# Second batch's frontend moved into the prologue, taps a step later, key scores ahead of values in even steps

**Profiler page.** How to read it: one execution, slowest core, us unless ns; L and a number is a source line. 1 busy time by engine, 2 the same in 40 slices (tenths; PEclk the granted TensorE clock), 3 DMA queues, 4 the chain that set the end, 5 groups by cost and what they waited for, 6 DMA issues and landing times.

```text
span 777.7 us, 12536 instructions
## 1 busy us (share of the span) xinstructions
PE 735.9 (95%) x4272; PEld 605.3 (78%) x4272; DVE 463.1 (60%) x838; ACT 366.1 (47%) x696; POOL 283.7 (36%) x252
## 2 busy tenths in 40 slices
PE   9777999899899989999899999999999999999997
PEld 8664777677677777777667888888788888888886
DVE  3774677867767776867575453635566564536232
ACT  3365566673866757476566333323133333333321
POOL 6776476666667666666452000000000100000000
PEclk9997999999999999999999999999999999999999
DMA  9142233324124232322411300000000000000000
GB/s 274 52 109 63 68 92 70 101 46 131 42 57 118 62 98 56 96 55 53 116 36 49 137 1 1 0 0 1 1 1 0 1 1 1 27 1 27 1 27 28
DMA packets 51784, 40.79 MB, mean 52 GB/s; under 512 B 32400, under 2 KB 40208, under 8 KB 51600
## 3 DMA queue, kind: packets, MB, share of 16 engines
q1 hardware_dynamic: 51584, 39.75, 19.3%
q10 hardware_dynamic: 144, 0.33, 0.1%
HBM read 26.16 MB, written 2.23 MB: 37 GB/s over the span
## 4 chain that ended last, share of the span: by engine, by line
PE 74%; DVE 8%; DMA 6%; issue 4%; SPq 3%; POOL 2%; ACT 2%; DVEq 0%; ACTq 0%; POOLq 0%
PE ps L83 18%; PE ps L84 18%; PE ps L85 17%; PE ps L433 6%; PE ps L416 6%; DMA ctrl_s<-in_ctrl 3%; PE ps L286 3%; DVE Qt L899 3%; PE ps L390 2%; DVE negmax L880 2%; DMA rsum<-usum 1%; PE ps L377 1%; DMA wqb_s<-in_wqb 1%; PE ps L378 1%; SPq L1319 1%
## 5 line engine op out<-in xcount | busy, mean ns | idle before, releaser
L1033 DVE SCALAR_TENSOR_TENSOR htmp<-ps,silu 128x512 f32<-128x512 f32 x64 | 44.3, 692 | 141.7 <-PE ps L85 131.7
L880 DVE TENSOR_REDUCE negmax<-ps 128x4 fp32r<-128x1024 f32 x64 | 78.2, 1221 | 74.7 <-PE ps L390 74.4
L1236 POOL TENSOR_TENSOR mrstd<-mvare,half 128x4 f32<-128x4 f32 x12 | 16.4, 1369 | 266.2 <-DVE mvare L1010 266.2
L619 ACT ACTIVATE H_hi<-htmp 128x512 fp32r<-128x512 f32 x80 | 50.6, 632 | 127.8 <-DVE htmp L1033 127.8
L761 ACT ACTIVATE silu<-ps 128x512 f32<-128x512 f32 x80 | 47.9, 598 | 107.1 <-PE ps L85 107.1
L1196 POOL TENSOR_TENSOR rows_s<-rows_s,sprod 128x768 f32<-128x768 f32 x40 | 73.9, 1847 | 54.4 <-ACT sprod L619 54.4
L668 ACT ACTIVATE E<-ps 128x512 f32<-128x512 f32 x128 | 73.8, 595 | 39.5 <-PE ps L85 33.9
L1147 POOL TENSOR_TENSOR Qt<-Qt,turned 128x512 f32<-128x512 f32 x64 | 83.2, 1299 | 13.2 <-issue 6.5
L899 DVE TENSOR_TENSOR Qt<-ps,cs_s 64x1024 f32<-64x1024 f32 x63 | 77.3, 1228 | 4.5 <-PE ps L378 2.6
L85 PE MATMUL ps<-Wd_hi,H_lo 128*128 128x256 f32 x256 | 72.4, 283 | 0.0
L84 PE MATMUL ps<-Wd_lo,H_hi 128*128 128x256 f32 x256 | 72.4, 283 | 0.0
(11 more groups left out here) (162 smaller groups left out, 1867.0 us busy)
## 6 DMA issues: line engine op xcount, KB each, us to landing
rB<-rdram SPq DMA_DIRECT2D x64, 128.0 KB, 3.0
turned<-Qt SPq DMA_DIRECT2D x126, 64.0 KB, 2.0
basis_s<-in_basis SPq DMA_DIRECT2D x8, 768.0 KB, 4.8
Wn<-rows_s SPq DMA_DIRECT2D x8, 384.0 KB, 3.3
X<-in_x SPq DMA_DIRECT2D x8, 256.0 KB, 3.3
QT_hi<-negmax SPq DMA_DIRECT2D x128, 1.0 KB, 2.0
wo_s<-in_wo SPq DMA_DIRECT2D x4, 512.0 KB, 4.1
out_x<-X SPq DMA_DIRECT2D x4, 512.0 KB, 2.9
```

The costliest lines, as they stand in the source:

```text
L619: return act.activation(dst, src, ACT.Copy, **kw)
L880: dve.tensor_reduce(negmax[:, n % 2, :, :], ps[:, 0:2, :].rearrange("p i (j k) -> p i j k", k=SEQ), AX.X, ALU.max, negate=True).then_inc(m ...
```

**Starting point.**

| what | value |
|---|---|
| time, median of 3 runs | 783.63 us (781.92 to 786.31) |
| profiled execution, its own time | 779.75 us |
| its span in the trace | 777.7 us |
| PE busy | 735.9 us (95%) |
| DVE, ACT, POOL busy | 463.1, 366.1, 283.7 us |
| granted PE clock, 40 to 50 us | 0.83, with PE busy 7.79 us |
| granted PE clock, 60 to 70 us | 0.64, with PE busy 4.47 us |
| granted PE clock, 70 to 80 us | 0.85, with PE busy 10.00 us |

**Reference program.**

```python
def _L0_attn_a_ref(hidden_states, q_a_w, ..., kv_b_w, o_w):      # 16 heads
    q_latent = _layernorm(hidden_states @ q_a_w.T, q_a_ln_w, q_a_ln_b)            # 192 wide
    q_nope = (q_latent @ q_b_w.T).reshape(B, S, N_HEADS, D_NOPE)
    q_rope = (q_latent @ q_rope_w.T).reshape(B, S, N_HEADS, D_ROPE)
    kv_mixed = hidden_states @ kv_a_w.T
    kv_latent, k_rope = (kv_mixed[..., :KV_LORA], kv_mixed[..., KV_LORA:])        # 64 and 64
    kv_latent = _layernorm(kv_latent, kv_a_ln_w, kv_a_ln_b)
    ...                                                       # rope on q_rope, k_rope; k, v from kv_latent
    scores = jnp.einsum('bqhd,bkhd->bhqk', q, k) * scale
    probs = jax.nn.softmax(scores, axis=-1)
    attn = jnp.einsum('bhqk,bkhd->bqhd', probs, v)
    return attn.reshape(B, S, N_HEADS * D_V) @ o_w.T
...
# feed-forward weights: six taps of control points for each row
w = 0.5 * (2.0 * p1 + (p2 - p0) * f + (2.0 * p0 - 5.0 * p1 + 4.0 * p2 - p3) * f2 + (3.0 * p1 - p0 - 3.0 * p2 + p3) * f3)
```

**Change tried.**

- Prologue: the latents of the first batch stand ahead of the folding products of the query weights; the second batch's x is loaded, normed and turned there. Half of a GpSimd subtraction of query weights goes to VectorE. The fourth query takes bank U in place of F.
- Steps 1 to 3: both latents of the second batch come in step 1 (the second one in bank O), and kT and ql are turned in front of step 3's work, ql through bank U.
- Taps: each is a step later, other than in the last batch; the load of the next batch's basis is issued ahead of the store of rows.
- Even steps: key scores stand in front of values and output, exponentials in front of U's copy.
- Later batches: in steps 2, 3 and 6 the splits and latent norms stand at other places; the first latent norm of the batch after next moves from step 7 to step 6.

```diff
...
@@ -243,6 +244,14 @@
         FE_X, FE_Z = 2, 2
         FE_LINKS = FE_X + TT * FE_Z
+        def links(t, dj):
+
+            return FE_LINKS * dj - (FE_X if t.b + dj else 0)
+
+        def tap_step(b, m):
+
+            return m if b == NB - 1 else m + 1
+
         BLOCKS = [(Wg, Wu, Wd, FFN // P, 0, 0), (Cz, Cx, Co, CONV // P, NCH, NCH * FFN // P),
                   (Wg, Wu, Wd, FFN // P, 2 * NCH, NCH * (FFN + CONV) // P)]
         M_ALL = NCH * (2 * FFN + CONV) // P
@@ -259,7 +268,7 @@
         UNITS = [(0, 0), (1, 0), (0, 1), (1, 1), (0, 2), (1, 2), (2, 0), (2, 1), (2, 2), (0, 3), (1, 3), (2, 3)]
         SWB = [5, 4, 5, 4, 5, 4, 0, 5, 4, 3, 5, 4]
-        JB = [(2, 3), (6, 7)]
+        JB = [(2, 3), (4, 7)]
         def unit_views(u):
@@ -326,9 +335,6 @@
             def turn_x(t, dj):
                 t.need(pe, xn_done, 1, dj + 1)
                 t.need(pe, f_lo, 5, 5 * dj)
-                if dj == 1:
-                    pe.wait_ge(rope_mul, LEAD)
-                    pe.wait_ge(qnope_done, LEAD)
                 for k in range(KT):
                     for i in range(TT):
                         c = (k * TT + i) * P
@@ -353,6 +359,8 @@
             def turn_q(t, dj, bank=F):
                 t.need(pe, z_done, 2, 2 * dj + 2)
                 t.need(pe, f_lo, 5, 5 * dj + (4 if bank is F else 3))
+                if bank is U:
+                    pe.wait_ge(u_copied, 1)
                 for i in range(TT):
                     turn(bank[:, i * P:(i + 1) * P], zq[:, i, 0:P])
                     last = turn(bank[0:QK2, SEQ + i * P:SEQ + (i + 1) * P], zq[:, i, P:QL])
@@ -363,11 +371,9 @@
                 idx = dq % PAIRS
                 if idx == 0:
                     t.need(pe, f_lo, 5, 5 * (dq // 8) + (5 if dq else 4))
-                if bank is F:
-                    pe.wait_ge(f_lo, 5)
                 if t.b == 0 and dq in (0, 4):
                     pe.wait_ge(wq_lo, 2 * (dq // 4) + 2)
-                    pe.wait_ge(wqr_lo, dq // 4 + 1)
+                    pe.wait_ge(wqr_lo[dq // 4], dq // 4 + 1)
                 if dq >= LEAD or t.b > 0:
                     t.need(pe, rope_mul, 8, dq)
                     t.need(pe, qnope_done, 8, dq)
@@ -456,12 +462,13 @@
             def step(n):
                 b, s = divmod(n, PAIRS)
                 t = Step(b, b)
-                if n == 1:
-                    turn_x(t, 1)
                 if s == 2 and 1 <= b < NB - 1:
                     turn_k(t, 1)
                 if s == 3 and 1 <= b < NB - 1:
                     turn_q(t, 1)
+                if n == 3:
+                    turn_k(t, 1)
+                    turn_q(t, 1, U)
                 if n + 1 < LAST:
                     row_scores(n + 1, 0)
                     row_scores(n + 1, 1)
@@ -470,21 +477,19 @@
                     key_scores(n, 1)
                 if n + LEAD < LAST:
                     query(t, s + LEAD)
-                if n == 2:
-                    latents(t, 1, 1)
+                if 0 < n < LAST and n % 2 == 0:
+                    key_scores(n, 0)
+                    key_scores(n, 1)
                 if n % 2 == 0 and 0 <= n // 2 - 1 < GROUPS:
                     values(n // 2 - 1)
                 if n % 2 == 0 and 0 <= (n - 6) // 2:
                     output((n - 6) // 2)
-                if 0 < n < LAST:
+                if 0 < n < LAST and n % 2 == 1:
                     key_scores(n, 0)
                     key_scores(n, 1)
-                if n == 3:
-                    turn_k(t, 1)
                 if n == 1:
                     latents(t, 1, 0)
-                if n == 3:
-                    turn_q(t, 1)
+                    latents(t, 1, 1, O)
                 if 2 <= n <= PAIRS // 2 + 1:
                     join_output(n - 2)
                 if s == 4 and b + 2 < NB:
@@ -591,12 +596,12 @@
             pe.wait_ge(ident_loaded, 16)
             turn_x(t0, 0)
             keep_warm(8)
-            join_query(0, 0)
-            join_query(0, 1)
             pe.wait_ge(wa_lo, 1)
             latents(t0, 0, 0)
             latents(t0, 0, 1, S1B)
-            keep_warm(32)
+            join_query(0, 0)
+            join_query(0, 1)
+            keep_warm(20)
             pe.wait_ge(zkn_ones, 1)
             pe.wait_ge(wq_lo, 2)
             turn_q(t0, 0, ST0)
@@ -604,7 +609,9 @@
             keep_warm(8)
             pe.wait_ge(wq_padded, 1)
             for q in range(LEAD):
-                query(t0, q, (Q, ST1, ST0, F)[q])
+                query(t0, q, (Q, ST1, ST0, U)[q])
+                if q == 1:
+                    turn_x(t0, 1)
             for i in range(TT):
                 row_scores(0, i)
             join_query(1, 0)
@@ -706,37 +713,43 @@
             def step(n):
                 b, s = divmod(n, PAIRS)
                 t = Step(b, b)
-                if n == 1:
+                if n == 0:
+                    exps(0, 0)
+                    exps(0, 1)
                     split_x(t, 1)
-                if n == 4:
+                if s == 2 and 1 <= b < NB - 1:
+                    split_k(t, 1)
+                if s == 3 and 1 <= b < NB - 1:
                     split_q(t, 1)
+                if n == 3:
+                    split_k(t, 1)
+                    split_q(t, 1, U)
                 if 3 <= n <= PAIRS // 2 + 2:
                     output_weights(n - 3)
                 if n + 2 < LAST:
                     q_split(n + 2)
                 if s == 5 and b + 2 < NB:
                     split_x(t, 2)
-                if s == 2 and 1 <= b < NB - 1:
-                    split_k(t, 1)
                 if n + LEAD < LAST:
                     q_nope(t, s + LEAD)
-                if s == 3 and 1 <= b < NB - 1:
-                    split_q(t, 1)
-                if n == 0:
-                    x_norm(t, 1)
                 if s == 2 and b >= 1 and b + 2 < NB:
                     x_norm(t, 2)
-                if n % 2 == 0 and s < TAPS and n < LAST:
-                    tap_products(t, s)
+                taps = [m for m in range(TAPS) if n < LAST and tap_step(b, m) == s]
+                for m in taps:
+                    if n % 2 == 0 and s > 0:
+                        tap_products(t, m)
+                if 0 < n < LAST and n % 2 == 0:
+                    exps(n, 0)
+                    exps(n, 1)
                 if n % 2 == 0 and 0 <= n // 2 - 1 < GROUPS:
                     u_copy(n // 2 - 1)
-                if n < LAST:
+                if 0 < n < LAST and n % 2 == 1:
                     exps(n, 0)
                     exps(n, 1)
-                if n % 2 == 1 and s < TAPS and n < LAST:
-                    tap_products(t, s)
+                for m in taps:
+                    if n % 2 == 1 or s == 0:
+                        tap_products(t, m)
                 if n == 3:
-                    split_k(t, 1)
                     x_norm(t, 2)
                 if n == LAST:
                     split_mx(Step(0, 0), 0, 0)
@@ -774,19 +787,21 @@
             copy(Wa[0][:], wa_s[:]).then_inc(wa_hi, 1)
             x_norm(t0, 0)
             split_x(t0, 0)
+            query_weights_rope(0)
             query_weights(0, 0)
             query_weights(0, 1)
-            query_weights_rope(0)
             split_q(t0, 0, ST0, 1)
             split_k(t0, 0, 1)
+            x_norm(t0, 1)
+            q_nope(t0, 0, Q)
             query_weights_rope(1)
-            for q in range(LEAD):
-                if q == 3:
-                    q_split(0)
-                q_nope(t0, q, (Q, ST1, ST0, F)[q])
+            q_nope(t0, 1, ST1)
+            q_nope(t0, 2, ST0)
+            q_split(0)
+            q_nope(t0, 3, U)
             query_weights(1, 0)
+            q_split(1)
             query_weights(1, 1)
-            q_split(1)
             for n in range(LAST + 1):
...
+            def query_weights_rope():
+
+                heads = slice(0, HG)
+                dve.wait_ge(wqr_hi, 1)
+                minus(Wq1[1][:, heads, KVL:P], wqr1_s[:, heads, :], Wq1[0][:, heads, KVL:P])
+                minus(Wq2l[0:QK2, heads, KVL:P], wqr2_s[0:QK2, heads, :], Wq2s[0:QK2, heads, KVL:P]).then_inc(wqr_lo[0], 1)
+
...
@@ -930,50 +957,47 @@
                 more = b + 2 < NB
                 if n + 1 < LAST:
                     q_rest(n + 1)
-                if n == 1:
-                    split_x(t, 1)
-                if n == 2:
-                    z_norm(t, 1, 0)
                 if n + 1 < LAST:
                     maxima(n + 1)
-                if n == 4:
-                    split_q(t, 1)
+                if n == 0:
+                    rope(t, 3, U)
+                    query_weights(1, 0)
+                    query_weights(1, 1)
+                    split_x(t, 1)
                 if s == 5 and more:
                     split_x(t, 2)
-                if n == 0:
-                    x_stats(t, 1)
-                    x_aggregate(t, 1, None)
+                if n == 3:
+                    split_k(t, 1)
+                    split_q(t, 1, U)
```

(102 more changed lines are left out.)

**Forecast.** PE was taken to bound the kernel, so only its idle time could be won: 2.5 + 7 + 2.5 + 9 - 2 = 19 us, from 783.6 to about 765 us, range 755 to 777.

**Outcome.** Change in run time: -1.5%.

| | before | after |
|---|---|---|
| time, median | 784.59 us (781.92 to 786.31, 4 runs) | 772.26 us (771.42 to 773.76, 4 runs) |
| ratio | | 0.9848, 95% interval 0.9814 to 0.9882 |
| profiled execution, its own time | 779.75 us | 771.42 us |
| its span | 777.7 us | 769.2 us |
| granted PE clock, 30 to 80 us | 0.86 | 0.97 |

The kernel became 1.5% faster: 12.3 us by the medians, 8.5 us between the two spans. The kernel before was profiled in an execution faster (779.75 us) than any of its four timed runs, so the traces explain 8.5 us and not all of the 12.3.

The account below looks back on a forecast made before the run.

Parts of the forecast that it names:

- Prologue, 2.5 us: Prologue: the chain from the first batch's latents to the first query starts earlier, no longer behind the folding products; 2.5 us won.
- Second batch's frontend, 7 us of stops and 2.5 us of clock: Second batch's frontend: four PE stops, 11.3 us together, shrink to about 4 us of new waits; clock returns 2.5 us.
- Later batches, 9 us won and 2 us charged: Batches behind: PE's waits for exponentials, the latent norm's bank and rope nearly vanish, 9 us; new key-score order costs 2 us.
- The rival: Even steps: key scores wait for the maxima's DMA, 0.8 us in each of 32, giving 790 us; slower had chance 0.07.
- The 2 us charged for the new order: Later batches: key scores ahead of values keep PE's work but leave the row of maxima less time; 2 us lost.

**Why the prediction was right on the whole and missed in the later batches.**

The prediction gave 765 us (755 to 777) and a faster kernel; the time is 772.3 us, 12.3 us less than before where 18.6 us had been forecast. The direction and the first half of the sum were right. That the time lies in the range in spite of a term that came to next to nothing is owed to the range's width. If a kernel counts as faster only from 2% on, the 1.5% are "same", to which the prediction gave 0.05. The steps of its sum:

- **Prologue, 2.5 us.** Taking the first batch's latents out from behind the folding products was to start the first queries earlier. The row scores of step 1 start at 31.57 us where they started at 33.80: 2.2 us. In the other six traces with this prologue they start at 31.57 to 32.50 us, so 1.3 to 2.2 us were won. Right, and a little high.
- **Second batch's frontend, 7 us of stops and 2.5 us of clock.** PE had stopped for 4.18, 1.60, 3.49 and 2.08 us there. These stops are gone, but new ones came to 6.4 us and not to the 4 us that the prediction left for them, and not in step 3, where it looked for them: 2.09 us in step 0 (VectorE's split of query weights), 3.18 us in step 2 (the value weights' fold, now behind two latent norms on VectorE) and 1.1 us for the rope. So stops gave 5.0 us for 7. The mean granted clock from 30 to 80 us rose from 0.86 to 0.97; the clock has two levels, 1.2 and 2.4 GHz, and it had been low around the long stops. Reckoned as the share of the clock missing times PE's busy time, 4.4 us were lost there before and 1.3 us after (0.83 over 7.45 us busy), 3.1 us won for 2.5. From step 1 to step 8 the kernel gains 8.5 us (47.25 us where it took 55.76), against 9.5 us forecast. Right in mechanism; the size came out nearly right since one part was low and the other high.
- **Later batches, 9 us won and 2 us charged.** This is the step that failed: it booked the removed stops as gained time. The old stops did go: 5.0 us for exponentials behind the basis load, 5.0 us for the latent norm's bank, 3.7 us for the rope. Yet PE's waits from 110 to 450 us are 19.0 us where they were 18.6, and from step 9 to step 63 the kernel takes 307.8 us where it took 307.6. With the new prologue and first steps alone, everything later as before, the kernel took 773.0 us. So this term is not 7 us but 1 to 3 (by the medians 0.8 us, by the ratios to the kernel before 3.1 us), and the noise covers it.
- **The rival**, that even steps' key scores would wait for the maxima's DMA for 0.8 us in each of 32 steps and give 790 us. It did not come in that size, but its mechanism is there: in five even steps, all in the last three batches, the key scores waited 0.41, 0.81, 1.19, 2.21 and 1.77 us for the landing of the maxima's DMA, 6.4 us for the 26 feared. With the old order of key scores and values put back alone these stops went, the same DMA held up step 1 of the batches for 12.5 us where it had been 6.5, and the kernel took 772.5 us, no difference that the runs can tell. The 2 us charged for the new order were thus neither borne out nor refuted.

**The main cause of the measured outcome** is the work ahead of step 9: the second batch's x is normed and turned in the prologue and its latents stand together in step 1, so PE stops for 6.4 us in place of 11.3 in steps 0 to 4 and runs at a higher mean clock. The kernel is 11.8 us ahead at step 9, and with the new prologue and first steps alone it takes 773.0 us against 781.7 us of the kernel before, ratio 0.9887.

**Where the expected gain of the later batches went:**

1. *A removed stop had been covering a full queue.* The row maxima go by a DMA of 1 KB into the query that the key scores read, and at a batch's end it stands in the SP queue behind the issues of basis (768 KB), control points, rows (384 KB) and inverses. In the third batch, from one pair of maxima to the next, the queue needed 6.4 us for ten issues, without a pause, before the change and 6.6 us after it. The two maxima were ready 6.3 us apart before, with PE's stop of 1.00 us for the latent norm's bank between them, and 5.1 us apart after, without it. So the DMA was issued 0.1 us behind its data before and is issued 1.5 us behind them now (over the batches 0.1 to 0.6 us before and 1.0 to 2.8 us after, in the last batch 3.0 and 4.1). Its slow landing is not new: 3.6 to 4.4 us at that place before, up to 4.6 us after, where 2.0 us is the median. Before, it landed 0.1 to 0.9 us ahead of the moment when PE was free for the key scores of a batch's step 1, in all batches but the last, where it came 1.1 us behind it and the exponentials later still; now PE waits for it there in each batch, 6.5 us in all. About what the removed stop of 1.00 us had cost in each batch came back at that place.

   With the front alone changed, and so with the norm's stop, the maxima were 6.3 us apart and their DMA was issued 0.1 to 0.7 us behind them (3.4 us in the last batch). With the norm in its new place it was 1.4 us for the third batch with the taps put back and 1.7 us with the old order of key scores, so neither of these made it late. With the basis loads of the later batches left out the stops at step 1 vanished, the waits from 105 to 410 us were 6.9 us less, part of that in even steps, and the kernel took 766.1 us; the ratios' intervals, 0.9780 to 0.9827 and 0.9814 to 0.9882, just overlap.

   That 2.0 us median for 1 KB is as large as what the Trainium skill, "DMA: Bandwidth & Descriptors", section "Anatomy of one DMA — SWDGE (gpsimd) path", states for DMAs issued from GpSimd, about 2.0 us fixed for each plus the bytes; these are issued from SP. The same page, section "Queues, rings and completion order", says that SP owns one row of rings, and that descriptors are consumed in ring order; a landing of 4.5 us behind the large transfers and of 2.7 us at the same step without the basis load fits that.
2. *A new wait was made by a placement.* VectorE's split of ql in step 3 was put in front of the rope product. The split waits for ScalarE, and the rope frees the bank of the next query: six stops grew from 0.52 to 1.12 us. With that one split put back behind the rope they are 0.28 us and the kernel took 768.1 us. By the ratios, 0.9833 against 0.9848, the runs do not tell the two kernels apart; in the traces PE's waits are 14.5 us for 20.1.
3. *The parts of the change lean on one another.* The later taps seemed worth little by themselves, yet without them the rest of the change costs 12 us over the kernel before: 794.0 us. With early taps, exponentials ahead of U's copy hold back the sums' DMA, the reciprocal and the rope behind the basis load. So the later taps, which came with the basis load's place ahead of the rows' store, mostly make up for what the new order of exponentials and the splits' new place would cost, and all of them together come out at next to nothing.

What stays open: how much each of the new order and the splits' new place costs when the taps are early (the two were not undone one at a time in that state); whether the norm's stop alone, put back, would bring the DMA's issue forward, as the one run that had it also had the splits, the taps and the order of before; whether the late issue or the slow landing of the maxima's DMA would have to be mended, as leaving out the basis load removed both; and the 3.8 us by which the medians differ more than the traced executions.

**What to carry to other kernels.**

Before a wait is booked as a gain, look up when the next input of the same instruction arrives, and what else used the time of the stop: a queue that issues without a pause sets a pace of its own, and a stop taken out of the faster engine comes back where it meets that queue. A small DMA whose data a step needs is priced with the queue in front of it and with its landing in that very stretch, not with the page's median, and moving large transfers within a full queue can make another DMA late: issued one step later here, they no longer held up the key scores of step 1, yet PE waited for the rope instead, up to 2.7 us in a batch, and the kernel took 781.6 us. An instruction that waits for another engine must not stand, on its own engine, ahead of one that frees a bank for TensorE.

**What was not expected of the hardware.**

- The landing of a 1 KB DMA rose from 2.0 us (median) to 4.5 us among some 1.2 MB of transfers of the same queue.
- Ten DMA issues of the SP queue took 6.4 us, about 0.6 us each; the issue of the 768 KB load took 0.57 us, that of a 1 KB DMA as much. At a batch's end this kept a DMA whose data were ready waiting for 1.5 us.
- A stop of PE of some 2.7 us came with a mean granted clock of 0.83 over ten microseconds, but stops of 2 us and more did not always: around 0.67 and 1.77 us the clock was 0.83 in the full change (390 to 400 us), and around the same two stops, 0.67 and 1.79 us, it was 1.00 with the split put back behind the rope; with the old order of key scores, a stop of 2.39 us left it at 1.00, one of 3.57 us came with 0.83. The stops of 1.12 us, one in each of six batches, were not followed by a lower clock: it was 1.00 from 110 to 350 us. One such stretch costs about 1.3 us (0.17 of 7.57 us busy), so a comparison of two single traces carries as much of chance.
- With the taps back at their old steps PE's waits grew by 17.1 us and the span by 24.8 us; the clock, 0.984 against 0.996, goes with most of the rest.
- Moving one pair of VectorE instructions of 0.42 us each, in six batches, by one place went with a span 4.4 us shorter in the traced executions.
